# Cross-attention and quantised FFN: readouts of four tiles as three reduced-precision products, work moved between VectorE, ScalarE and GpSimd, and new orders

**Profiler page.** One profiled execution on the slowest core, in us unless ns is written; L12 is line 12 of the kernel. 1 busy time (PEld: TensorE's weight loads), 2 busy tenths in 40 slices (PEclk: granted clock), 3 DMA queues, 4 the chain that ended last, 5 costly groups with the idle time before them and its releaser, 6 DMA issues.

```text
span 63.6 us, 1282 instructions
## 1 busy us (share of the span) xinstructions
PE 57.6 (91%) x345; PEld 42.9 (67%) x345; DVE 46.4 (73%) x159; ACT 46.2 (73%) x89; POOL 35.7 (56%) x91
## 2 busy tenths in 40 slices
PE   5999689699999999999999999999999798989910
PEld 1358386199898988888858676858686294689600
DVE  2536249297359982795888899899799999999530
ACT  1639735997999999999994792989786897942100
POOL 4342205939201899695838988864887767920000
PEclk9999999999999999999999999999999999999997
DMA  0778999999400010286022728939174616222522
GB/s 0 267 259 253 364 373 386 409 406 404 174 3 0 10 41 5 50 162 128 0 41 41 150 56 170 149 79 189 27 139 83 163 35 132 88 82 82 170 82 88
DMA packets 15023, 9.13 MB, mean 143 GB/s; under 512 B 11556, under 2 KB 13864, under 8 KB 15016
## 3 DMA queue, kind: packets, MB, share of 16 engines
q1 hardware_dynamic: 15008, 9.05, 53.3%
q10 hardware_dynamic: 8, 0.00, 0.0%
HBM read 5.24 MB, written 1.05 MB: 99 GB/s over the span
## 4 chain that ended last, share of the span: by engine, by line
PE 70%; DMA 11%; issue 4%; SPq 3%; ACT 2%; POOL 2%; DVE 2%; DVEq 0%; POOLq 0%
PE ps_v L390 22%; PE ps_sp L369 13%; DMA w_sb<-in_L_ffn_w_dram 11%; PE ps_h L420 9%; PE ps_sp L379 6%; PE ps_o L460 5%; PE ps_v L460 3%; POOL q L1151 2%; PE ps_sp L420 2%; PE ps_in L341 1%; PE ps_o L328 1%; PE ps_in L328 1%; SPq L225 1%; ACT probs L617 1%; PE ps_h L402 1%
## 5 line engine op out<-in xcount | busy, mean ns | idle before, releaser
L390 PE MATMUL ps_v<-ctx_sb,probs_T 128*128 128x256 f32 x64 | 15.3, 383 | 0.0
L390 PEld LDWEIGHTS ps_v<-ctx_sb,probs_T 128*128 128x128 f32 x64 | 11.7, 190 | 2.2 <-issue 0.3
L863 DVE TENSOR_SCALAR_CACHE_REDUCE hidden<-ps_h 128x1024 f32<-128x1024 f32 x6 | 7.3, 1217 | 0.8 <-PE ps_h L420 0.6
L420 PE MATMUL ps_h<-w_T,q_T 128*128 128x512 bf16 x28 | 7.2, 380 | 0.0
L1066 POOL TENSOR_SCALAR ln_ve<-ln_mv 128x2 f32<-128x2 f32 (+1 forms) x5 | 1.0, 193 | 10.5 <-DVE ln_mv L774 10.5
L630 ACT ACTIVATE dev<-x,x_sum 128x256 f32<-128x256 f32 x8 | 4.0, 501 | 3.2 <-DVE x L824 3.2
L812 DVE CUSTOM_DVE_ANT_0 neg_s<-ps_sp,mask_bias 128x512 f32<-128x512 f32 x7 | 4.8, 687 | 2.0 <-PE ps_sp L369 1.9
L617 ACT ACTIVATE probs<-neg_s,neg_max 128x513 f32<-128x513 f32 x8 | 5.7, 715 | 0.3 <-DVE neg_max L812 0.3
L771 DVE BATCH_NORM_STATS2 ln_stats<-x_sb 128x6 f32<-128x256 f32 x8 | 3.1, 419 | 3.9 <-DMA x_sb<-in_x_dram 3.9
L650 ACT ACTIVATE q_i<-hidden,qscale 128x1024 int16<-128x1024 f32 x5 | 5.7, 1139 | 0.0
L379 PE MATMUL ps_sp<-ident,probs 128*128 128x128 f32 x32 | 4.9, 274 | 0.6 <-ACT probs L617 0.6
(11 more groups left out here) (137 smaller groups left out, 144.5 us busy)
## 6 DMA issues: line engine op xcount, KB each, us to landing
ctx_sb<-in_ctx_dram SPq DMA_DIRECT2D x4, 512.0 KB, 8.2
w_sb<-in_L_ffn_w_dram SPq DMA_DIRECT2D x2, 512.0 KB, 7.8
w_sb<-in_L_ffn_w_dram SPq DMA_DIRECT2D x1, 1024.0 KB, 9.9
out_dram<-x_sb SPq DMA_DIRECT2D x8, 128.0 KB, 1.7
x_sb<-in_x_dram SPq DMA_DIRECT2D x3, 256.0 KB, 8.4
x_sb<-in_x_dram SPq DMA_DIRECT2D x2, 128.0 KB, 2.8
q_Ti<-q_i SPq DMA_TRANSPOSE x11, 3.1
w_T<-w_int SPq DMA_TRANSPOSE x4, 3.1
```

Of the source, the lines that this page charges most:

```text
L390: last = nc.tensor.matmul(ps_v[:, 0:D], probs_T[:, t % 2, c * P:(c + 1) * P], ctx_sb[:, t // TB, c, :], start=(c == 0), stop=(c == MC - 1))
L420: last = nc.tensor.matmul(h_bank(t)[:, n * FH:(n + 1) * FH], q1_T[:, t, dc, :], w1_T[:, n * (FC // 2):(n + 1) * (FC // 2), dc, :], start=( ...
L863: nc.vector.tensor_scalar(hidden[:, t % 3], h_bank(t)[:, :], 0.0, 0.0, ALU.min, ALU.min, accum_out=hidden_min[:, t:t + 1]).then_inc(hidden ...
```

**Old kernel.**

| what | before |
| --- | --- |
| median time | 65.6 us |
| profiled execution: its own time, its span | 65.43 us, 63.6 us |
| mean granted TensorE clock | 0.994 |
| TensorE busy | 57.6 us (91%) |
| VectorE busy | 46.4 us (73%) |
| ScalarE busy | 46.2 us (73%) |
| GpSimd busy | 35.7 us (56%) |
| readout, all eight tiles (L390), TensorE busy | 15.3 us in 64 records |
| VectorE: low part of a 128x512 array from PSUM (L788) | 686 ns each |
| VectorE: output of one tile (L927) | 475 ns each |
| VectorE: cast of 128x1024 int16 to bf16 (L904) | 417 ns each |
| GpSimd: cast of 128x256 int16 to bf16 (L1101) | 398 ns each |
| GpSimd: weight integers, 128x1024 (L1096) | 1042 ns each |
| ScalarE: one pass over 128x1024 float32 (L603) | 1055 ns each |
| GpSimd: normalise, 128x256 float32 (L1084) | 556 ns each |

**Computes.**

```python
def _quant_weight(w):
    gamma = jnp.mean(jnp.abs(w)) + EPS                  # EPS = 1e-5
    return jnp.clip(jnp.round(w / gamma), -1.0, 1.0) * gamma
def _quant_act(x):
    scale = Q_MAX / jnp.clip(jnp.max(jnp.abs(x), axis=-1, keepdims=True), EPS)
    return jnp.clip(jnp.round(x * scale), -Q_MAX - 1.0, Q_MAX) / scale
def bitlinear(x, w):
    return jnp.einsum('bsi,oi->bso', _quant_act(x), _quant_weight(w))

def xattn(hidden_states, memory_tokens, memory_mask):   # (4,256,256), (4,512,256), (4,512)
    scores = jnp.einsum('bsd,bmd->bsm', hidden_states, memory_tokens) / sqrt(256)
    scores = jnp.where(memory_mask[:, None, :], scores, -1e30)
    attn = jax.nn.softmax(scores, axis=-1)
    return jnp.einsum('bsm,bmd->bsd', attn, memory_tokens)   # the readout; 0 where no key is allowed

x = x + xattn(layernorm(x), ctx, mask)
x = x + bitlinear(square(relu(bitlinear(layernorm(x), w1))), w2)   # w1 (1024,256), w2 (256,1024)
```

**Modification.** The readouts of tiles 2 to 5 use a high and a low part of the probabilities and of the context rows, all float32r, in three groups of products; ScalarE makes the high part of the context rows, GpSimd their low part, VectorE the low part of the probabilities. VectorE copies the mask rows of batches 2 and 3. VectorE makes all weight integers; GpSimd casts the turned activations of tiles 0 to 2. The outputs of tiles 0 to 3 are scaled by ScalarE and added by GpSimd. The sum of a weight's magnitudes is one matmul with two columns. The last output is made in two column halves, the second of them stored by ScalarE's queue. All engines' lists are reordered.

```diff
+HALVED = (1, 3)
+CAST = 3
+SHARED = 4
...
             def prob_transposes(t):
...
+                elif halved(t - 1):
+                    pe.wait_ge(plo_done, t - TB * HALVED[0])
...
+            def readout_high(t):
+                b = t // TB - HALVED[0]
+                pe.wait_ge(p_copied, t + 1)
+                pe.wait_ge(ctxlo_done, b + 1)
+                pe.wait_ge(x1_done, t)
+                for part in (ctx_hi, ctx_lo):
+                    for c in range(MC):
+                        nc.tensor.matmul(ps_v[:, 0:D], probs_T_hi[:, t % 2, c * P:(c + 1) * P], part[:, b, c, :],
+                                         start=(part is ctx_hi and c == 0), stop=False)
+
+            def readout_low(t):
+                pe.wait_ge(plo_done, t - TB * HALVED[0] + 1)
+                for c in range(MC):
+                    last = nc.tensor.matmul(ps_v[:, 0:D], probs_T_lo[:, t % 2, c * P:(c + 1) * P],
+                                            ctx_hi[:, t // TB - HALVED[0], c, :], start=False, stop=(c == MC - 1))
+                last.then_inc(v_done, 1)
...
             def weight_sum(w):
...
-                for half in range(2):
-                    last = nc.tensor.matmul(ps_h[:, (1 - w) * FH:(1 - w) * FH + 1], ones[:],
-                                            w_abs_sum[:, 2 * w + half:2 * w + half + 1],
-                                            start=(half == 0), stop=(half == 1))
-                last.then_inc(wsum_done, 1)
+                nc.tensor.matmul(ps_h[:, (1 - w) * FH:(1 - w) * FH + 2], shares[:], w_abs_sum[:, 2 * w:2 * w + 2],
+                                 start=True, stop=True).then_inc(wsum_done, 1)
...
+            def output_product_half(n, parts):
                 pe.wait_ge(half_copied[n], 1)
-                pe.wait_ge(out_ready, T - 2)
...
+                pe.wait_ge(out_ready, T - 2 - SHARED)
+                pe.wait_ge(half_hidden, 1)
+                for part in parts:
+                    for j in range(n * FC // 2, (n + 1) * FC // 2):
+                        last = nc.tensor.matmul(last_bank(part), q2_T[:, LAST % 3, j, :], w2_T[:, part, j, :],
+                                                start=(j == 0), stop=(j == FC - 1))
+                    if n == 1:
+                        last.then_inc(o_done, 1)
...
             output_product(0)
+            q1_transposes(6)
             hidden_product(5)
-            q1_transposes(6)
             hidden_product(6)
+            q1_transposes(7)
             output_product(1)
-            q1_transposes(7)
+            hidden_product_half(0)
             output_product(2)
-            hidden_product_half(0)
             hidden_product_half(1)
+            output_product(3)
             q2_transposes(5)
-            output_product(3)
+            output_product(4)
             q2_transposes(6)
-            output_product(4)
             output_product(5)
             q2_transposes_half(0)
             output_product(6)
             q2_transposes_half(1)
-            output_product_half(0)
-            output_product_half(1)
+            output_product_half(0, (0, 1))
+            output_product_half(1, (0,))
+            output_product_half(1, (1,))
...
+            def ctx_rows_high(b):
+                act.wait_ge(ctx_in[b], 16)
+                nc.scalar.activation(ctx_hi[:, b - HALVED[0]], ctx_sb[:, b], ACT.Copy).then_inc(ctxhi_done, 1)
...
+            def output_scaled(t):
+                act.wait_ge(o_done, t + 1)
+                act.wait_ge(oscale_done, t + 1)
+                nc.scalar.activation(x_sb[:, t], o_bank(t), ACT.Copy, scale=oscale[:, t:t + 1]).then_inc(o_scaled, 1)
...
+            def probs_low(t):
+                dve.wait_ge(p_copied, t + 1)
+                if t - 2 >= TB * HALVED[0]:
+                    dve.wait_ge(v_done, t - 1)
+                nc.vector.tensor_tensor(probs_T_lo[:, t % 2], ps_p, probs_T_hi[:, t % 2], ALU.subtract).then_inc(plo_done, 1)
...
+            def weight_integers(w, half):
+                dve.wait_ge(wround_done, 2 * w + half + 1)
+                nc.vector.tensor_scalar(weight_half(w, half, "int"), weight_half(w, half, "round"), 1.0, -1.0,
+                                        ALU.min, ALU.max).then_inc(wint_done, 1)
...
+            def last_output(part):
+                dve.wait_ge(o_done, T + part)
+                dve.wait_ge(oscale_done, T)
+                nc.vector.scalar_tensor_tensor(out=x_sb[:, LAST, part * P:(part + 1) * P], in0=last_bank(part),
+                                               scalar=oscale[:, LAST:T], in1=x1[:, LAST, part * P:(part + 1) * P],
+                                               op0=ALU.mult, op1=ALU.add).then_inc(out_ready, 1)
...
+            def output_added(t):
+                pool.wait_ge(o_scaled, t + 1)
+                nc.gpsimd.tensor_tensor(x_sb[:, t], x_sb[:, t], x1[:, t], ALU.add).then_inc(out_added, 1)
+
+            def cast_q2(t):
+                pool.wait_ge(q2_turned[t % 2], 16 * (t // 2 + 1))
+                nc.gpsimd.tensor_copy(q2_T[:, t % 3], q2_Ti[:, t % 2]).then_inc(q2_cast_pool, 1)
+
+            def ctx_rows_low(b):
+                pool.wait_ge(ctxhi_done, b - HALVED[0] + 1)
+                nc.gpsimd.tensor_tensor(ctx_lo[:, b - HALVED[0]], ctx_sb[:, b], ctx_hi[:, b - HALVED[0]],
+                                        ALU.subtract).then_inc(ctxlo_done, 1)
```

More of the change, by code:

```diff
@@ L69, in attention_and_ffn @@
         ident_b = sbuf("ident_b", [P, P], bf16)
-        ones = sbuf("ones", [P, P], f32)
+        shares = sbuf("shares", [P, P], f32)
         neg_half = sbuf("neg_half", [P, TB], f32)
@@ L189, in attention_and_ffn @@
         half_copied = [sem("half_copied0"), sem("half_copied1")]
-        o_done, out_ready, stored = sem("o_done"), sem("out_ready"), sem("stored")
+        o_done, o_scaled, out_added, out_ready, stored = (sem(n) for n in ("o_done", "o_scaled", "out_added", "out_ready", "stored"))
         def ctx_bank(b, dc):
@@ L208, in o_bank, with last_bank @@
             return (ps_o, ps_v)[t % 2][:, 0:D]
+        def last_bank(part):
+            return (ps_v, ps_h)[part][:, 0:P]
         def flat(w, name):
@@ L247, in store, with store_first_part @@
                 b, i = divmod(t, TB)
-                sp.wait_ge(out_ready, t + 1)
+                if t < SHARED:
+                    sp.wait_ge(out_added, t + 1)
+                else:
+                    sp.wait_ge(out_ready, t - SHARED + 1)
                 sp.dma_start(out_d[b, :, i, :], x_sb[:, t, :]).then_inc(stored, 16)
+            def store_first_part():
+                sp.wait_ge(out_ready, T - SHARED)
+                sp.dma_start(out_d[B - 1, :, TB - 1, 0:P], x_sb[:, LAST, 0:P]).then_inc(stored, 16)
             sp.dma_start(x_sb[:, 0], x_d[0, :, 0]).then_inc(x_tile_in, 16)
@@ L284, in _ @@
             store(6)
[L285 to L286 removed]
+            store_first_part()
+            sp.wait_ge(stored, 16 * (T + 1))
         @block.tensor
@@ L447, in output_product @@
             def output_product(t):
-                if t < TURNED:
-                    pe.wait_ge(q2_cast, t + 1)
+                if t < CAST:
+                    pe.wait_ge(q2_cast_pool, t + 1)
+                elif t < TURNED:
+                    pe.wait_ge(q2_cast, t + 1 - CAST)
                 else:
@@ L691, in _ @@
             x_high(1)
+            softmax_exp(1)
             weight_abs_sum(1, 0)
             weight_abs_sum(1, 1)
-            softmax_exp(1)
+            deviation_squares(0)
             deviation(0)
+            probs_copy(1)
             ctx_high(2, 0)
+            ctx_high(2, 1)
             softmax_exp(2)
-            probs_copy(1)
-            ctx_high(2, 1)
-            deviation_squares(0)
             x_high(2)
-            softmax_exp(3)
+            ctx_high(3, 0)
             probs_copy(2)
             weight_round(0, 0)
+            ctx_rows_high(2)
+            deviation(1)
+            weight_round(0, 1)
+            softmax_exp(3)
+            ctx_high(3, 1)
             deviation_squares(1)
[L706 to L709, removed]
+            probs_copy(3)
+            deviation(2)
+            x_high(3)
             softmax_exp(4)
-            probs_copy(3)
-            x_high(3)
-            deviation(2)
             deviation_squares(2)
-            weight_round(1, 0)
+            probs_copy(4)
             softmax_exp(5)
-            probs_copy(4)
-            weight_round(1, 1)
             deviation_squares(3)
             deviation(3)
+            weight_round(1, 0)
+            probs_copy(5)
+            deviation_squares(4)
             deviation(4)
-            deviation_squares(4)
-            probs_copy(5)
+            softmax_exp(6)
             square_to_integers(0)
-            softmax_exp(6)
+            probs_copy(6)
+            weight_round(1, 1)
+            deviation_squares(5)
             deviation(5)
+            softmax_exp(7)
             square_to_integers(1)
[L728 to L731, removed]
             probs_copy(7)
```

(140 more changed lines are left out.)

149 lines of the change are left out of this document (81 added, 68 removed).

**Outcome.** Run time went up by 4.7%.

The changed kernel takes 68.52 us (median of 11 runs, 67.26 to 69.12) against 65.17 us (10 runs, 64.58 to 65.83): the ratio is 1.047 with a 95% interval of 1.039 to 1.055. It is slower. Medians are over all runs, while ratios and their intervals compare the fast runs of the two kernels alone, so the two measures can differ by some tenths of a per cent. The two profiled executions took 68.24 us and 65.43 us and have spans of 66.4 us and 63.6 us.

A forecast was written before the change was run, and what follows sets the result against it. TensorE was taken to bound the kernel from about 12.7 to 53 us. Gains of 1.3, 0.35, 0.8 and 0.1 us summed to 2.55 us, less 0.5 us given back, for 63.5 us, range 61.8 to 65.5 us.

The forecast's parts named there:

- The readout as twelve float32r products of 117 ns, 0.33 us saved per tile: On TensorE, twelve 256-column products replace a 1.73 us float32 readout, taking 1.4 us: 1.3 us saved for four tiles.
- Weight sums halved and 0.35 us saved: On TensorE, a weight sum of 0.39 us becomes half of that, saving 0.35 us for both.
- The strongest way to a slower kernel: Readout weight loads at 190 ns cost 2.2 us, GpSimd casts delay late quantisation 1.5 us: about 67.2 us; slower, 0.10.
- I count 0.8 us: Late TensorE waits, 0.47 us for a copy and about 0.6 us around transposes, filled by other products: 0.8 us gained.
- I give back 0.5 us: Allowance of 0.5 us against the gain for added GpSimd casts, ScalarE passes and VectorE low parts, which now feed TensorE.
- none was on the chain: The work added to GpSimd, ScalarE and VectorE was not on the chain of waits before, but each now feeds TensorE.
- TensorE bounds the kernel from 12.7 to 53 us, so its saved time shortens the span: The chain of waits there lies almost wholly on TensorE, so work taken off it should shorten the span.
- The split last output saves 0.1 us: At the kernel's end, making the last output in two halves saves perhaps 0.1 us.

**Why the prediction was wrong.**

The forecast was 63.5 us (61.8 to 65.5), a gain of 2.1 us; measured were 68.5 us, a loss of 3.35 us by the medians. By the two profiled executions the loss is 2.8 us: 1.7 us before the end of the arithmetic and 1.1 us in the tail, the time from VectorE's last operation to the end of the span. The main cause is two holds that the change put on a chain through several engines. GpSimd's new pass over the context rows held VectorE for 2.2 us at 24 us, and the second weight's work, now late, put a DMA turn of 1.31 us directly ahead of a turn that the chain needed. With the pass in four pieces and the second weight's rounding, integers and turns put back early, the time fell from 68.1 to 65.8 us between two kernels with the same rearranged stores (ratio to the kernel before 1.048 and 1.012), and the arithmetic ended 0.48 us before that of the kernel before. So the two account for the whole of the 1.7 us and more. The rest, the longer tail, was not mended by rearranging the stores and its cause is open.

- **The readout as twelve float32r products of 117 ns, 0.33 us saved per tile.** Right. They took 1.41 us instead of 1.73 us, 118 ns each.
- **Weight sums halved and 0.35 us saved.** About right, 0.31 us: the first took 0.28 us from its start to the next product, instead of 0.39 us, the second 0.14 us instead of 0.34 us.
- **"The strongest way to a slower kernel" was that float32 weight loads of 190 ns set the pace, with a further 1.5 us from GpSimd's casts.** Neither is what made the kernel slower. The loads were recorded at 188 ns each and the pace was still 118 ns: twelve loads make 2.26 us in products that took 1.41 us, so their recorded times overlap. With the casts put back on VectorE no gain could be seen (four runs, 67.35 to 69.54 us). The sum of 67.2 us was wrong as well: the 2.2 us are counted from the readouts of the kernel before, so the 1.3 us of gain had to go too, and 63.5 + 1.3 + 2.2 + 1.5 is 68.5 us. That this is the measured time is luck. The low chance given to slower, 0.10, rested on these two only.
- **"I count 0.8 us" of late idle time filled.** This step failed most. In the kernel before, TensorE waited 0.9 us there (0.5 us for a copy, and 0.4 us and not 0.6 us around the transposes); in the changed kernel it waited 1.8 us, for casts of tiles 4 and 5 and for a quantisation, and 3.6 us instead of 1.5 us over all. The forecast took the new late order of TensorE by itself and left out the DMA queue's order, which was in the same diff. The turn of half the second weight, 1.31 us of issue, moved from 37.08 us to 44.15 us, directly ahead of the turn of tile 1's second activations. The latter frees a buffer for ScalarE's square of tile 3, on which the deviation of tile 7, its quantisation on VectorE, the hidden reduction of tile 5, GpSimd's quantisations and TensorE's last transposes follow in a row. ScalarE waited 2.23 us there; with the weight's turns early it waited 0.42 us, the transposes of tile 6 started 1.5 us earlier and the kernel took 67.2 us instead of 68.5 us. That run moved the weight's rounding and integers too; that the turn is what cost is read from the trace.
- **"I give back 0.5 us" for the passes on ScalarE, GpSimd and VectorE.** Mis-sized, and priced as queue time only; "none was on the chain" stopped being true by the change itself. GpSimd's casts, estimated at 1.2 us or more, took 1.04 us each. The pass of 2.51 us on GpSimd held VectorE's quantisation of tile 0 for its whole length: 2.50 us instead of 0.35 us, on the way to the first weight's turn and to the scores of tile 5. With the pass in four pieces the operation took 0.83 us, the kernel 67.7 us, and the arithmetic ended 0.7 us earlier; with no pass at all it took 0.35 us and, the readouts being plain again, 67.6 us. The Trainium skill's page "SBUF — State Buffer", section "Who interferes with whom", says that GpSimd and VectorE share one pair of SBUF ports and that whichever comes first holds it for the whole instruction, with `tensor_scalar` among the VectorE operations that can need it and `tensor_reduce` not. By that rule VectorE waits until GpSimd's pass ends. The trace agrees: GpSimd began 0.16 us before VectorE's `tensor_scalar`, which ended 0.15 us after GpSimd's pass, and a `tensor_reduce` of 0.41 us amid the pieces was not held.
- **TensorE bounds the kernel from 12.7 to 53 us, so its saved time shortens the span.** True of the kernel before, no longer of this one. With GpSimd's pass in pieces TensorE came to the first FFN product about 1.3 us too early and waited for the turned weight: there the gain of the readouts became a wait.
- **The split last output saves 0.1 us.** The tail after VectorE's last operation became 1.1 us longer. Within the tail one store's issue took 1.52 us instead of 0.33 us and held back the two stores behind it. Neither spreading the stores over two queues (68.5 us, tail 3.6 us) nor storing the last output whole besides (68.1 us, tail 3.7 us) shortened it. With outputs 0 to 3 made by VectorE, and so stored from 54.7 us on, it fell to 2.7 us, but the arithmetic ended 1.9 us later (68.9 us). In the kernel with the pass in pieces, the second weight early and the stores rearranged, leaving out four of the stores changed the ratio to the kernel before from 1.012 to 0.996. So the late stores cost time, 0.5 to 1.0 us; why one of the last issues takes 1.0 to 2.2 us is open.

**What to carry to other kernels.**

When a diff reorders several engines, the DMA queue is one of them: follow each turn or load from its place in the queue to the buffer that it frees, since a turn of 1.31 us stood directly ahead of a needed one here, and with it and the rest of its weight's work put early the arithmetic ended 1.5 us sooner. A pass moved to GpSimd is priced not by GpSimd's idle time alone but also by what VectorE does at that moment; keep such passes short or in pieces. And time taken off the engine that bounds a kernel is only a gain if what it waits for next comes earlier too.

**What the runs showed of the hardware.**

- A GpSimd `tensor_tensor` over 128x1024 float32 took 2.51 us and held a VectorE `tensor_scalar` from SBUF to SBUF for all of it (2.50 us instead of 0.35 us). Late in the changed kernel smaller holds show too: 0.79 us instead of 0.34 us beside GpSimd's cast, 1.02 us instead of 0.48 us beside its additions, and 0.48 us again in the kernel without them.
- Twelve float32r products of 128x128 by 128x256 took 0.94 + 0.47 = 1.41 us, 118 ns each, although each weight load was recorded at 188 ns.
- A store's issue took 0.33 us as a rule, but 1.0 to 2.2 us for one of the last three on its queue in the changed kernel and all its variants (0.56 us for the last one in the kernel before). This is shown, not explained.
- A weight's DMA turn of 128x1024 two-byte integers took 1.31 us of issue on its queue, and the next turn was issued 0.04 us after it.
